# Running eight top-2 experts on gathered token rows instead of on all tokens, in a decoder kernel

## What was changed

Routing also works out, for each token and each of its two experts, the row of that pair in a list of 8 x 512 rows; a pair past the capacity gets a spare row. The expert stage scatters the token rows into a scratch in memory by 32 indirect transfers of 128 rows (16 tiles, two experts each), reads each expert's 512 rows back, transposes them on TensorE and applies the norm's scale and shift on the way out of PSUM. It runs each expert on one block instead of four, stores the results, gathers them by 32 indirect transfers, and VectorE adds them times their gates to X. The loops over experts are unrolled. The scratch is filled with zeros in the warping stage, and there SyncE also issues all early loads but those of the warping stage itself.

```diff
@@ constants
+    own = np.array([e in SPARSE for e in range(E0)], np.float32)
+    base = np.array([SPARSE.index(e) * SEQ - 1 if e in SPARSE else 0 for e in range(E0)], np.float32)
+    spare = SLOTS + np.arange(P, dtype=np.float32)[:, None]
+    c["c_slots"] = np.concatenate([np.broadcast_to(own, (P, E0)), base - spare, spare], axis=1).astype(np.float32)
@@ dtw_stage, SyncE
             for k in range(BLOCKS):
                 for b in range(0, NB, 2):
                     to_lane(sp, k, b)
+            for group in later:
+                group.issue(sp)
+            sp.wait_ge(emptied, 1)
+            rows_in, rows_out = scratch
+            fill = rows_in.rearrange("(p a) d -> p (a d)", p=P)
+            width = K["zeros"].shape[1]
+            for k in range(FILLS0):
+                sp.dma_start(fill[:, k * width:(k + 1) * width], K["zeros"][:]).then_inc(K["cleared"], 16)
+            sp.dma_start(rows_out[SLOTS:SLOTS + P, :], K["zeros"][:, 0:P]).then_inc(K["cleared"], 16)
             sp.wait_ge(framed, 1)
@@ dtw_stage, GpSimd
+            g.memset(K["zeros"][:], 0.0).then_inc(emptied, 1)
@@ 
+DENSE_FIRST = list(range(0))
+DENSE_LAST = list(range(E0 - 0, E0))
+SPARSE = [e for e in range(E0) if e not in DENSE_FIRST + DENSE_LAST]
+SLOTS = len(SPARSE) * SEQ
+FILLS0 = 3
@@ route_top2_stage, VectorE
             ve.wait_ge(vec, 23)
+            own, base, spare = early.slots[:, 0:E0], early.slots[:, E0:2 * E0], early.slots[:, 2 * E0:2 * E0 + 1]
+            ve.tensor_tensor(place[:], cum[:], bc(base, 1, TILES), ALU.add).then_inc(vec, 1)
+            ve.scalar_tensor_tensor(ok[:], cum[:], float(CAPACITY), bc(own, 1, TILES), ALU.is_le, ALU.mult).then_inc(vec, 1)
+            ve.wait_ge(vec, 25)
+            ve.tensor_tensor(place[:], place[:], ok[:], ALU.mult).then_inc(vec, 1)
+            ve.wait_ge(vec, 26)
+            for j in range(2):
+                ve.scalar_tensor_tensor(pick[:, j], rank[:], float(j), place[:], ALU.is_equal, ALU.mult).then_inc(vec, 1)
+            ve.wait_ge(vec, 28)
+            ve.tensor_reduce(slot_f[:], pick[:], AX, ALU.add).then_inc(vec, 1)
+            ve.wait_ge(vec, 29)
+            ve.tensor_scalar(slot_u[:], slot_f[:].rearrange("p j t -> p (j t)"), spare, None, ALU.add)
@@ moe_top2_stage (the loops over experts and blocks give way to these)
+        @block.gpsimd
+        def _(g):
+            g.wait_ge(K["cleared"], K["cleared_total"])
+            for t in range(TILES):
+                for j in range(2):
+                    n = j * TILES + t
+                    g.indirect_dma_start(rows_in, bass.IndirectOffsetOnAxis(slot_u[:, n:n + 1], 0), h[:, t, :], None,
+                                         bounds_check=SLOTS - 1, oob_is_err=False).then_inc(scattered, 16)
+            g.wait_ge(stored, 16 * NS)
+            for t in range(TILES):
+                for j in range(2):
+                    n = j * TILES + t
+                    g.indirect_dma_start(back[:, t, j, :], None, rows_out,
+                                         bass.IndirectOffsetOnAxis(slot_u[:, n:n + 1], 0)).then_inc(returned[(2 * t + j) // GG], 16)
+        def load(queue, n):
+            e, par = order[n], n % 2
+            queue.wait_ge(o_done, last_unit[n - 2] + 1)
+            queue.dma_start(w1[:, par, :], w["w1"][e]).then_inc(w_in[par], 16)
+            queue.dma_start(w2[:, par], w["w2"][e].rearrange("(f p) d -> p f d", p=P)).then_inc(w_in[par], 16)
+        def store(queue, k):
+            queue.wait_ge(o_out, S0 + k + 1)
+            queue.dma_start(rows_out[k * SEQ:(k + 1) * SEQ, :].rearrange("(c p) d -> p c d", p=P),
+                            yrow[:, k].rearrange("p (c d) -> p c d", d=P)).then_inc(stored, 16)
@@ SyncE
+            sp.wait_ge(scattered, 16 * 2 * TILES)
+            for k in range(NS):
+                sp.dma_start(xrow[:, k], rows_in[k * SEQ:(k + 1) * SEQ, :].rearrange("(c p) d -> p c d", p=P)).then_inc(row_in[k], 16)
+            for n in range(first_load, E0):
+                load(sp, n)
+                k = last_unit[n - 2] - S0
+                if 0 <= k < NS:
+                    store(sp, k)
...
@@ TensorE (u counts the blocks of work, here one for each expert)
+            def up(u):
+                n, e, b = units[u]
+                if n >= 2:
+                    pe.wait_ge(w_in[n % 2], 32 * (n // 2))
...
+            for u in range(len(units)):
+                if u == S0:
...
+                    turn(u)
+                up(u)
+                if S0 <= u < SN:
+                    turn(u + 1)
+                if u not in (0, S0, SN + 1):
+                    down(u - 1)
+                if u == SN:
+                    down(u)
@@ VectorE, after the last expert
+            def take_back(k, u):
+                ve.wait_ge(returned[k], 16 * GG)
+                ve.wait_ge(o_out, u)
+                for j in range(2):
+                    if j:
+                        ve.wait_ge(added, k + 1)
+                    for t in range(k * GG // 2, (k + 1) * GG // 2):
+                        st = ve.scalar_tensor_tensor(X[:, t, :], back[:, t, j, :], gate[:, j, t:t + 1], X[:, t, :], ALU.mult, ALU.add)
...
@@ decoder
-        norm_stage(nc, K, "norm_ssm", X, XT, early=[E[n] for n in names])
-        dtw_stage(nc, K, E["dtw"])
+        norm_stage(nc, K, "norm_ssm", X, XT, early=[E["dtw"]])
+        dtw_stage(nc, K, E["dtw"], [E[n] for n in names[1:]], scratch)
```

More of the change, by code:

```diff
@@ L970, with dtw_stage @@
 BIG = 1e30
-def dtw_stage(nc, K, early):
+def dtw_stage(nc, K, early, later, scratch):
     X, XT, ps, ones = K["X"], K["XT"], K["ps"], K["ones"]
@@ L1010, in dtw_stage @@
         path = s.sb("path", [P, SEQ])
-        iotas, squared, ab, dist_sq, rooted, moved, mins, rows, back, vec, zeroed, framed, marked, passed, looked, moved3, spread = (
+        iotas, squared, ab, dist_sq, rooted, moved, mins, rows, back, vec, zeroed, framed, marked, passed, emptied, looked, moved3, spread = (
             s.sem(n) for n in ("iotas", "squared", "products", "dist_sq", "rooted", "moved", "mins", "rows",
-                               "back", "vec", "zeroed", "framed", "marked", "passed", "looked", "moved3", "spread"))
+                               "back", "vec", "zeroed", "framed", "marked", "passed", "emptied", "looked", "moved3", "spread"))
         moved2 = [s.sem(f"moved2_{h}") for h in range(2)]
@@ L1667, in route_top2_weights, with route_top2_stage @@
     early.load(early.tri[:], w["before"])
-def route_top2_stage(nc, K, hT, early, comb):
+    early.slots = early.tile("slots", [P, 2 * E0 + 1])
+    early.load(early.slots[:], w["slots"])
+def route_top2_stage(nc, K, hT, early, comb, rank, slot_u):
     ps, upper, ones = K["ps"], K["upper"], K["ones"]
@@ L1678, in route_top2_stage @@
         gt = s.sb("gt", [P, TILES, E0, E0])
-        rank = s.sb("rank", [P, TILES, E0])
+        ok = s.sb("slot_taken", [P, TILES, E0])
+        place = s.sb("place", [P, TILES, E0])
+        pick = s.sb("picked", [P, 2, TILES, E0])
+        slot_f = s.sb("slot", [P, 2, TILES])
         mask = s.sb("mask", [P, TILES, E0])
@@ L1762, in moe_top2_first, with moe_top2_stage @@
         early.load(early.w2[:, e], w["w2"][e].rearrange("(f p) d -> p f d", p=P))
-def moe_top2_stage(nc, K, hT, w, early, first, comb, keep):
+def moe_top2_stage(nc, K, hT, w, early, first, early_norm, h, comb, keep, slots, scratch):
     X, ps, ident = K["X"], K["ps"], K["ident"]
     FT = HID0 // P
-    CR = 2
+    NS = len(SPARSE)
+    GG = 4
+    rows_in, rows_out = scratch
+    rank, mask_s, slot_u = slots
     with Stage(nc, "moe0") as s:
         w1, w2, b1, b2 = first.w1, first.w2, early.b1, early.b2
-        b1e = s.sb("b1_expert", [P, 2, FT])
@@ L1773, in moe_top2_stage @@
         combT = s.sb("comb_t", [E0, TILES, P])
         hid = s.sb("hidden", [P, 2, FT, SEQ])
-        (w_in0, w_in1, h_done, h_out, o_done, o_out, ct, ct_out, kept, bias_in) = (s.sem(n) for n in (
-            "w_in0", "w_in1", "hidden_done", "gelu_done", "out_done", "out_read", "comb_turned", "comb_copied", "kept", "bias_in"))
+        xrow = s.sb("slot_rows", [P, NS, TPB, P])
+        xgT = s.sb("slot_rows_t", [P, 2, SEQ])
+        yrow = s.sb("slot_results", [P, NS, SEQ])
+        back = s.sb("results", [P, TILES, 2, P])
@@ new lines, in moe_top2_stage @@
+        own = s.sb("own_gates", [P, TILES, E0])
+        pick = s.sb("picked", [P, 2, TILES, E0])
+        gate = s.sb("gate", [P, 2, TILES])
+        (w_in0, w_in1, h_done, h_out, o_done, o_out, ct, ct_out, kept, scattered, stored, turned, x_ready, gated, added) = (s.sem(n) for n in (
+            "w_in0", "w_in1", "hidden_done", "gelu_done", "out_done", "out_read", "comb_turned", "comb_copied", "kept",
+            "scattered", "stored", "rows_turned", "rows_ready", "gated", "added"))
+        row_in = [s.sem(f"rows_in{k}") for k in range(NS)]
@@ L1777, in moe_top2_stage @@
+        returned = [s.sem(f"returned{k}") for k in range(2 * TILES // GG)]
         w_in = (w_in0, w_in1)
         block = s.block()
```

(153 more changed lines are left out.)

## What the kernel has to compute

```python
capacity = ceil(2.0 * N / E)                     # N = 2048 tokens, E = 8 experts: 512
gates = softmax(flat @ Wgate)
_, top_inds = top_k(gates, 2)
mask = zeros((N, E), bool).at[arange(N)[:, None], top_inds].set(True)
pos = cumsum(mask, axis=0) * mask - 1
keep = (pos < capacity) & mask                   # the first 512 tokens of an expert are kept
exp_in = zeros((E, capacity, d)).at[e_flat, p_eff].set(flat[t_flat], mode='drop')
hmid = gelu(einsum('ecd,edf->ecf', exp_in, W1) + b1)      # d = 128, f = 512
exp_out = einsum('ecf,efd->ecd', hmid, W2) + b2
moe = zeros((N, d)).at[t_flat].add(exp_out[e_flat, p_g] * gate[:, None])
return x + moe
```

## Baseline

| what | value |
| --- | --- |
| median of 3 runs | 1759.54 us (1758.7 to 1760.7) |
| profiled execution, time / span | 1757.38 us / 1755.6 us |
| TensorE matmul busy over the span | 1318.1 us (75%) |
| VectorE / ScalarE / GpSimd busy | 1083.4 / 922.4 / 366.6 us |
| mean granted TensorE clock | 0.886 of full speed |
| expert stage, up matmuls L1822 | 256 records, 123.8 us busy |
| expert stage, down matmuls L1830 | 1024 records, 118.2 us busy |
| Gelu L1859 / weighted add L1878 | 88.0 / 36.0 us busy |

### One profiled run, no edit

The page is one execution under the profiler, slowest core; times in us unless marked ns, Lnnn a source line. Parts: engine busy times, 40 slices in busy tenths (PEclk is TensorE's granted clock), DMA queues, the critical chain, the costliest instruction groups (busy, mean ns, idle before and its releaser), DMA issues. The chain is left out here.

```text
span 1755.6 us, 28226 instructions
## 1 busy us (share of the span) xinstructions
PE 1318.1 (75%) x9558; PEld 789.2 (45%) x9558; DVE 1083.4 (62%) x2236; ACT 922.4 (53%) x1528; POOL 366.6 (21%) x535
## 2 busy tenths in 40 slices
PE   2699999999950015688866999994588886739996
PEld 2366666656640014444453767673322222524442
DVE  2599998989955679777633111118888885443334
ACT  1387887878820016566632444434677775423333
POOL 3176776767821003000000000003100000000000
PEclk9699999999975558899966999997899998759999
DMA  4211111111110100000000000000000001100000
GB/s 144 63 66 57 66 66 58 65 58 66 55 27 7 12 1 0 2 2 2 2 25 0 13 24 12 24 0 1 1 1 1 1 1 45 27 1 0 0 0 24
DMA packets 40689, 44.68 MB, mean 25 GB/s; under 512 B 9096, under 2 KB 36592, under 8 KB 40144
## 3 DMA queue, kind: packets, MB, share of 16 engines
q1 hardware_dynamic: 38080, 42.56, 7.7%
q10 hardware_dynamic: 2496, 0.62, 0.2%
HBM read 40.68 MB, written 1.70 MB: 24 GB/s over the span
## 5 line engine op out<-in xcount | busy, mean ns | idle before, releaser
L1570 ACT ACTIVATE softmax_probs<-bank 128x512 f32<-128x512 f32 (+1 forms) x448 | 231.7, 570 | 125.0 <-PE bank L1479 68.1
L1535 DVE TENSOR_REDUCE softmax_neg_max<-bank 128x2 f32<-128x1024 f32 (+1 forms) x192 | 218.7, 1176 | 58.0 <-PE bank L1435 34.0
L1878 DVE SCALAR_TENSOR_TENSOR X<-bank,experts_gates,X 128x128 f32<-128x128 f32 x128 | 36.0, 345 | 199.9 <-PE bank L1830 199.9
L1859 ACT ACTIVATE moe_hidden<-bank,moe_b_expert 128x512 f32<-128x512 f32 x128 | 88.0, 687 | 133.6 <-PE bank L1822 133.6
L842 DVE SCALAR_TENSOR_TENSOR units_convolved<-bank,ssm_taps,units_convolved 128x509 f32<-128x509 f32 x192 | 143.1, 745 | 14.5 <-ACT units_convolved L752 9.6
L1310 POOL MEMSET attn_v<- 128x8192 f32 x2 | 13.9, 6926 | 607.3 <-SPq L43 607.3
L1467 PE MATMUL bank<-attn_q_split,attn_k_split 64*128 64x512 bf16 (+3 forms) x512 | 101.9, 346 | 49.5 <-ACT softmax_probs L1570 26.0
L1822 PE MATMUL bank<-XT,experts_first_w 128*128 128x512 f32 x256 | 123.8, 620 | 1.7 <-DVE X L1871 1.7
L1830 PEld LDWEIGHTS bank<-experts_first_w,moe_hidden 128*128 128x128 f32 x1024 | 118.1, 192 | 11.5 <-issue 11.5
L1493 PE MATMUL bank<-softmax_probs,attn_v 128*32 128x512 f32 (+3 forms) x1024 | 117.7, 532 | 6.7 <-ACT softmax_probs L1570 6.6
L932 POOL TENSOR_TENSOR units_c_decayed<-units_c_decayed,units_b_c_t 128x768 f32<-128x768 f32 x64 | 116.4, 1819 | 20.8 <-ACT units_b_c_t L765 20.8
(11 more groups left out here) (374 smaller groups left out, 2780.4 us busy)
## 6 DMA issues: line engine op xcount, KB each, us to landing
units_c_decayed<-scratch_cum_decay SPq DMA_DIRECT2D x64, 384.0 KB, 3.5
experts_first_w<-in_ffn_w_dram SPq DMA_DIRECT2D x16, 256.0 KB, 3.0
ssm_w_conv<-in_ssm_winT_dram SPq DMA_DIRECT2D x1, 1152.0 KB, 9.4
ssm_x_t<-in_ssm_xT_dram SPq DMA_DIRECT2D x4, 256.0 KB, 5.3
ssm_w_gate<-in_ssm_winT_dram SPq DMA_DIRECT2D x1, 1024.0 KB, 11.6
experts_moe_w<-in_ffn_w_dram SPq DMA_DIRECT2D x1, 1024.0 KB, 4.8
out_dram<-X SPq DMA_DIRECT2D x4, 256.0 KB, 2.4
ssm_seg_stationary<-scratch_cum_parts SPq DMA_DIRECT2D x48, 8.0 KB
```

Of the source, the lines that this page charges most:

```text
L1535: ve.tensor_reduce(dst[:, :, two[0]], src, AX, ALU.max, negate=True).then_inc(s1_read, 1)
L1570: ac.activation(pt[:, kt % 2, i, two[0]:two[-1] + 1, q0:], ps[S2[n % RING_S]][:, 0:len(two) * w].rearrange("p (j q) -> p j q", q=w), ACT.E ...
L1859: ac.activation(hid[:, b % 2, f, :], ps[n % 2][:], ACT.Gelu, bias=b1e[:, par, f:f + 1]).then_inc(h_out, 1)
```

## Expected

TensorE was taken to set the time where the change acts. The old path of 252 us becomes 197 us, saving 55 us, and moving early loads saves about 5.5 us: 1699 us predicted, range 1658 to 1738.

## On the chip

The edit saved 3.5% of the run time.

The changed kernel takes 1697.82 us (median of 4 runs, 1696.56 to 1702.74), against 1759.81 us for the kernel before: a ratio of 0.9653, 95% interval 0.9633 to 0.9673, or 62 us less.

What follows compares the result with a forecast made beforehand.

Steps and rivals of the forecast that it cites:

- 32 scatters: Serial phase on GpSimd before the first expert row can be read: 1.3 us each, 42 us in all.
- landing and load of the first rows: Between the scatters and the first expert: landing and row load, 6 us.
- first two experts: Expert stage: the first two experts run at a low clock, 17 us.
- six more experts: Expert stage: 6 x 12.6 = 76 us, each expert with its transposes, up and down matmuls and weights' wait.
- copy and store: After the last down matmuls: the store of results, 3.5 us.
- 32 gathers: Serial phase of indirect transfers after the last store: 1.3 us each, 42 us.
- last landing, adds and stage change: End of the expert path, after the gathers: last adds, 5 us.
- TensorE set the stage's time before, and the cut would show: Expert stage: TensorE busy 234.2 of 235 us; cutting 32 blocks to 8 removes three quarters of this work.
- The price of an indirect transfer: Scatters and gathers: estimated 1.3 us each, between 0.47 us per plain issue and 3.0 us per load landing.
- the strongest way to a slower kernel: Indirect transfers don't overlap: 64 x 3.0 = 192 instead of 84 us, about 1807 us; chance of slower overall 0.11.
- Weights become a new wait in front of each expert: Expert n+2's load waits for expert n's down matmuls; issue and landing about 4.3 us, an expert about 12.6 us.
- Moving the early loads: Norm ahead of the warping stage: about 5.5 us saved; issue and zero fill hide behind VectorE's row scan in warping.

## Looking back

### Why the prediction was right

The forecast was 1699 us, and the kernel takes 1697.8 us. The main cause is the one that it named: **the experts' matmul work fell to a quarter (by three quarters of the 234 us that TensorE was busy there, some 176 us), and two serial phases of indirect transfers (82 us) and a wait for weights (32 us with what it did to the clock) gave about two thirds of that back.** With the matmul work put back to 32 blocks and all else left as changed, the kernel took 1843.8 us, 146 us more than the changed kernel and 84 us more than the kernel before. Without the cut there is no gain.

Term by term, by the trace of the changed kernel (from routing's first added operation at 924.96 us to the next norm at 1121.83 us):

| term of the sum | forecast, us | measured, us |
| --- | --- | --- |
| added routing operations | 2 | 2.0 |
| 32 scatters (first to end of last, 928.35 to 970.48) | 42 | 42.1, and 1.4 before them to start the stage |
| landing and load of the first rows (to 974.74) | 6 | 4.3 |
| first two experts, up to the first copy of results (991.40) | 17 | 16.7 |
| six more experts (to 1069.72) | 76 | 78.3 |
| last down matmuls (to 1073.29) | 4 | 3.6 |
| copy and store (to 1076.55) | 3.5 | 3.3 |
| 32 gathers (to 1116.24) | 42 | 39.7 |
| last landing, adds and stage change (to 1121.83) | 5 | 5.6 |
| **sum** | **197** (its terms as listed give 197.5) | **197** |

The old path was 252.4 us, from routing's last operation at 933.32 us to the next norm, whose first row in the trace of the kernel before is

```profile
1185.77 1.64 DVE L115 BATCH_NORM_STATS2 norm_ffn_stats<-X 128x6 f32<-128x128 f32 x8 [0.32 <-PEq L43]
```

So the expert part gained 55.6 us, where 55 were forecast. That the sum is so close is in part luck: the landing and load of the first rows took 1.7 us and the gathers 2.3 us less than forecast, the six experts 2.3 us and the start of the stage 1.4 us more.

- **TensorE set the stage's time before, and the cut would show.** Right. Before, it was busy for 234 of 235 us at a granted clock of 0.99. After, it is busy for 75 of 99 us at 0.85.
- **The price of an indirect transfer, taken as 1.3 us between the bounds of 0.47 us (one plain issue) and 3.0 us (one load from issue to landing).** Right, and by some luck, since no row priced it: a scatter of 128 rows starts every 1.28 us, a gather every 1.25 us. The transfers overlap, and GpSimd's issue is the limit: 0.97 us busy and 0.30 us between two, while the last scatter had landed at most 2.2 us after it started and the adds of the last gather began 2.6 us after it started. With half of the transfers left out (the second choice of each token) the kernel took 1660.0 us, 38 us less; 16 x 1.28 + 16 x 1.25 is 40 us. That also rules out the strongest way to a slower kernel, 64 full landings of 3.0 us one after the other. The Trainium skill ("DMA: Bandwidth & Descriptors", "Anatomy of one DMA — SWDGE (gpsimd) path") gives some 2.0 us fixed for one transfer issued on this path and says that "the fixed cost is dominated by completion latency, not setup latency". A spacing of 1.25 us agrees with transfers that don't wait for each other's completion; for a train of 32 it is then the issue, as measured here, and not that fixed cost that sets the length.
- **Weights become a new wait in front of each expert.** The mechanism was right, and its size came out by errors that offset each other. The forecast added transposes, up matmuls, down matmuls and wait to 12.6 us for an expert (its four terms give 12.7); an expert took 13.05 us (78.3 / 6). The wait was put at 4.3 us and measured 3.5 to 3.7, the transposes were put at 0.9 us and took 0.4. The up matmuls were put at 3.8 us, at full clock, and took 5.5 us on average (6.28, 3.95, 5.55, 5.40, 5.40, 6.29): the lower clock in the up matmuls was left out. TensorE came out of three of the six waits at 1.2 GHz or close to it (granted clock 0.50, 0.60 and 0.50), after two more it restarted at 1.00 and fell to 0.50 within 1.5 us, and after one it stayed at 1.00. With all weights loaded ahead the kernel took 1665.8 us, 32 us less than the changed one, of which the six waits themselves are only 21.8 us. An expert then takes 7.7 us with 3.85 us of up matmuls, and the clock in that part is 0.96 instead of 0.85. So the double buffer, which was wide enough when an expert took 29 us, gave back 32 us of the gain. The Trainium skill ("TensorE: Matmul & The Clock Gate", "Part 1: The HAM clock gate") says that the gate follows how busy the engine has been of late and that "activity releases the throttle". The rows agree in the main: five of the six waits were followed by a stretch at 0.50, and behind each of them the clock was back at 1.00 by the down matmuls (3.74 us a block, 3.73 before the change); but one wait of the same length left the clock at 1.00.
- **Moving the early loads was to give 5.5 us.** Right where it acts: from its first operation on, the norm ahead of the warping stage is 6.0 us shorter than before, and the warping stage, under which the loads' issue and the zero fill were to hide, is 0.8 us longer (111.0 us before, 111.8 after). The forecast read 518.5 us, the end of VectorE's last copy, as the end of the norm's copies; ScalarE's last one ended at 519.0. The changed kernel with the loads put back took 1705.0 us, 6 to 7 us more. Alone, on the kernel before, the move gave 1757.7 against 1759.5 us, an interval of 3.9 us faster to 1.9 slower. Its 4.9 us in place are seen in the trace, but not at the end, and that stays open.

In short: the two traces differ by 60.8 us. Of these, 55.6 us come from the experts and 5.2 us from the norm and the warping stage. The rest are stages that nothing changed: 2.7 us shorter ahead of the norm and 0.5 us between warping and routing, 3.1 us longer behind the experts. These nearly cancel, so a forecast right to 1 us owes that last bit to chance. The medians differ by 62 us.

### What to carry to other kernels

Before work is cut from a stage, ask what its length was hiding: here a double buffer that was invisible at 29 us for an expert cost 5 us for each expert at 8 us of work, half as much again as the waits themselves, because the clock fell to its lower level in or right behind five of the six waits. Price a train of indirect gathers or scatters like these (128 rows of 512 bytes each) by the number of transfers times the issue time on the issuing engine, and put it on the path unless independent work of that length stands beside it: 32 took 40 to 42 us here. Where a queue of issues on an idle engine outlasts a short stage, moving it under a long serial one gives the difference back, but check that it reaches the end.

### What the runs showed of the hardware that wasn't expected

- The first indirect transfer of the kernel took 2.54 us on GpSimd, the later scatters 0.97 us, the gathers 0.94 us, with 0.30 us between any two. That spacing was the same with 16 transfers in a phase as with 32.
- Two waits of the same length (3.63 and 3.60 us) ended differently: after one TensorE ran at 0.50 of its clock, after the other at 1.00. After two others (3.73 and 3.52 us) it restarted at 1.00 and fell to 0.50 only while it was busy again. An up record took from 0.59 to 1.22 us within the eight experts. Why the waits ended differently wasn't tried.
- Stretches of unchanged code moved with the granted clock: from the end of the expert stage to the cross attention's norm took 335.8 us at 0.90 before, 341.0 us at 0.88 in the changed kernel, and 347.6 us at 0.86 in the trace with the weights loaded ahead. This is the size of a small change's whole effect.
